# Moving a weight fold, a weight split and the quantisation scales between the stages of a four-layer kernel

### What does this kernel compute?

```
x = x + tanh(g_xattn[l]) * xattn_l(layernorm(x), ctx)      l = 0..3
x = x + tanh(g_ffn[l])   * ffn_l(layernorm(x))

xattn_l: q = x Wq, k = ctx Wk, v = ctx Wv; softmax(q k^T * scale) v; Wo, bo
         l = 0: 8 heads of 64;  l = 1: 16 heads of 8, with bq, bk, bv;
         l = 2, 3: 16 heads of 64
ffn_0:   two of 8 experts per BATCH, picked from the mean token:
         gelu(x Wd + bd) * weight, then Wu, bu          (bottleneck 64)
ffn_1:   two of 8 experts per TOKEN: (silu(x Wg) * x Wu) Wdown
ffn_2:   the same with gates from a softmax and two shared experts
ffn_3:   activations and weights rounded to 8-bit integers with a scale,
         (silu(x Wg) * x Wu) Wdown                      (352 wide)
```

### What does the change do?

- Layer 1's fold moves from MoE 0's gating into layer 0's last turns. TensorE forms the keys at turn 31 (`keys1`) and eight heads of N at each of turns 33 and 34 (`values1`), in place of the dummies there; ScalarE evacuates them at turns 32 to 35. The value weights come transposed from the host (`wvT1`, one more load among the small ones, two fewer in layer 1's weights), and GpSimd spreads them over the heads at turns 25 and 27. The bias row is added to one head only.
- The gating stands alone, with 4, 14 and 6 dummy matmuls between its parts. ScalarE runs a gelu on a constant before the loop (`table`).
- GpSimd and VectorE load four picks with one register load.
- The split of MoE 1's weights goes into the last eight tiles of layer 1, 256 columns a tile.
- The quantisation scales move into the first group of MoE 1, spread over experts 0 to 6.

```diff
@@ pool, attention step @@
+                    if a.l == 0 and isinstance(t, int) and t in (25, 27):
+                        pool.wait_ge(s.small_loaded, SMALL)
+                        half, heads = (kvm_a, slice(0, 8)) if t == 25 else (kvm_b, slice(8, 16))
+                        pool.tensor_tensor(half[:, :, :], wvT1[:, :].unsqueeze(1).to_broadcast([P, 8, DC + 1]),
+                                           hmask[:, heads].unsqueeze(2).to_broadcast([P, 8, DC + 1]), ALU.mult).then_inc(s.kvm_made, 1)
...
+                    if a.l == 1 and isinstance(t, int) and 24 <= t < 32:
+                        n = t - 24
+                        cols = slice(256 * n, 256 * n + 256)
+                        pool.wait_ge(s.f1_loaded, 64)
+                        split(w_high[:, cols], w_low[:, cols], moe1[:, 0:2, :, :].rearrange("p a e n -> p (a e n)")[:, cols], s.w_split, 2 * n)
@@ pool, MoE 0 @@
-            for b in range(BATCHES):
-                for k in range(2):
-                    e = pool.value_load(picks0[0:1, k, b:b + 1], min_val=0, max_val=EXPERTS - 1)
-                    ins = pool.tensor_copy(wd_sel[:, b, BN * k:BN * k + BN], wd_all[:, ds(e * BN, BN)])
-                ins.then_inc(s.wd_made, 1)
-            pool.wait_ge(s.f1_loaded, 64)
-            split(w_high[:, 0:2 * EXPERTS * P], w_low[:, 0:2 * EXPERTS * P], moe1[:, 0:2, :, :].rearrange("p a e n -> p (a e n)"), s.w_split, 0)
+            picked = [pool.alloc_register(f"down_pick{n}") for n in range(4)]
+            for b in range(0, BATCHES, 2):
+                pool.load(picked, picks0[0:1, b:b + 2, :].rearrange("p b k -> p (b k)"))
+                for n in range(4):
+                    e = pool.snap(picked[n], min_val=0, max_val=EXPERTS - 1)
+                    ins = pool.tensor_copy(wd_sel[:, b + n // 2, BN * (n % 2):BN * (n % 2) + BN], wd_all[:, ds(e * BN, BN)])
+                    if n % 2:
+                        ins.then_inc(s.wd_made, 1)
@@ scalar @@
+            def keys1(q):
+                act.wait_ge(s.kT_done, q + 1)
+                act.activation(kT[:, BANK * q:BANK * q + BANK], S[0][:, BANK * q:BANK * q + BANK], ACT.Copy).then_inc(s.m_evac, 1)
+            def values1(q):
+                a1 = ATTN[1]
+                act.wait_ge(s.mn_done, a1.mn0 + q + 1)
+                by_parity = N[0:a1.K, 8 * q:8 * q + 8, :].rearrange("p (c e) d -> p e c d", e=2)
+                for e in range(2):
+                    ins = act.activation(by_parity[:, e, :, :], n1_banks[q][e][0:a1.K, :].rearrange("p (c d) -> p c d", d=D),
+                                         ACT.Identity, scale=tg[0:a1.K, 1:2])
+                ins.then_inc(s.n_evac, 1)
...
+                    if a.l == 0 and isinstance(t, int):
+                        if t in (32, 33):
+                            keys1(t - 32)
+                        if t in (34, 35):
+                            values1(t - 34)
...
+            act.activation(table[:, :], eps[:, :], ACT.Gelu).then_inc(s.table_warm, 1)
@@ vector @@
-                dve.tensor_scalar(add_row[:, :], bo_in[:, a.l, :], tg[:, a.l:a.l + 1], 1.0 / a.H, ALU.mult, ALU.mult).then_inc(s.add_row_made, 1)
+                dve.tensor_scalar(add_row[:, :], bo_in[:, a.l, :], tg[:, a.l:a.l + 1], 1.0 if a.small else 1.0 / a.H, ALU.mult, ALU.mult).then_inc(s.add_row_made, 1)
...
-                    dve.tensor_tensor(row, row, bias, ALU.add).then_inc(s.add_row_made, 1)
+                    dve.tensor_tensor(row[:, 0, :], row[:, 0, :], add_row[DC:DC + 1, :], ALU.add).then_inc(s.add_row_made, 1)
...
             def up_weights(b):
+                if b % 2 == 0:
+                    dve.load(picked, picks0[0:1, b:b + 2, :].rearrange("p b k -> p (b k)"))
                 for k in range(2):
                     rows = slice(BN * k, BN * k + BN)
-                    e = dve.value_load(picks0[0:1, k, b:b + 1], min_val=0, max_val=EXPERTS - 1)
+                    e = dve.snap(picked[2 * (b % 2) + k], min_val=0, max_val=EXPERTS - 1)
...
                     gather(K0 + e, 0, e)
+                    if l == 1:
+                        weight_scales(e)
@@ tensor @@
+            def keys1():
+                K = DC + 1
+                pe.wait_ge(s.attn_w_loaded, W_LOADS[1])
+                for q in range(2):
+                    mm(S[0][:, BANK * q:BANK * q + BANK], wk_in[0:K, 0:P], ctxT[0:K, BANK * q:BANK * q + BANK]).then_inc(s.kT_done, 1)
+            def values1(q):
+                K = DC + 1
+                pe.wait_ge(s.kvm_made, q + 1)
+                if q == 1:
+                    pe.wait_ge(s.m_evac, ATTN[1].mn0 + 1)
+                for h in range(8):
+                    cols = slice(P * (h // 2), P * (h // 2) + P)
+                    ins = mm(n1_banks[q][h % 2][0:K, cols], (kvm_a, kvm_b)[q][:, h, :], wo_in[:, 0:P])
+                ins.then_inc(s.mn_done, 1)
...
                         pe.wait_ge(s.sub_done, a.tile0 + TILES - 1)
-                        keep_busy(WARM_DRAIN, S[0])
+                        if a.l == 0 and t == 31:
+                            keys1()
+                        elif a.l == 0 and t in (33, 34):
+                            values1(t - 33)
+                        else:
+                            keep_busy(WARM_DRAIN, S[0][:, 0:P] if a.l else S[1][:, 0:P])
...
+            pe.wait_ge(s.n_evac, ATTN[2].mn0)
+            keep_busy(WARM_POOLED, S[1])
             pe.wait_ge(s.route_step, ROUTE["pooled"])
             mm(OX[0:16, 0:8], pooled[:, :], gwT[:, 0, :]).then_inc(s.f0_logits, 1)
+            keep_busy(WARM_PICKS, S[1])
+            pe.wait_ge(s.route_step, ROUTE["picked0"])
...
+            pe.wait_ge(s.f0_idx, 1)
+            pe.wait_ge(s.m_evac, ATTN[2].mn0)
+            keep_busy(WARM_COLUMNS, S[1])
             pe.wait_ge(s.f0_cols_evac, 1)
...
+WARM_POOLED, WARM_PICKS, WARM_COLUMNS = 4, 14, 6
```

More of the change, by code:

```diff
@@ L149, in __init__ @@
         self.f0_cols_evac = sem("f0_cols_evac")
+        self.table_warm = sem("table_warm")
         self.wd_made = sem("wd_made")
@@ L306, in flamingo_program @@
         bq_scaled = sb("bq_scaled", [P, 1])
-        kvm = arena[:, 0:16 * (DC + 1)].rearrange("p (h k) -> p h k", h=16)
+        wvT1 = sb("wvT1", [P, DC + 1])
+        table = sb("table", [P, 1])
+        kvm_a = arena[:, 10368:10368 + 8 * (DC + 1)].rearrange("p (h k) -> p h k", h=8)
+        kvm_b = arena[:, 11392:11392 + 8 * (DC + 1)].rearrange("p (h k) -> p h k", h=8)
         kT = M[:, 0:8, :].rearrange("p h d -> p (h d)")
@@ L448, in _ @@
             load(bq_in[:, :], io["L1_xattn_bq"].rearrange("(p a) -> p a", a=1), s.small_loaded)
+            load(wvT1[:, :], io["L1_v_T"], s.small_loaded)
             load(router_b[:, :], io["L1_ffn_router_b"].partition_broadcast(P), s.small_loaded)
@@ L664, in gates, with prep @@
                 act.wait_ge(s.tg_made, 1)
-            def prep(a, between=None, columns=None):
+            def prep(a, between=None):
                 K = a.K
@@ L674, in prep @@
                     between()
-                if a.small:
-                    for q in range(2):
-                        act.wait_ge(s.kT_done, q + 1)
-                        act.activation(kT[:, BANK * q:BANK * q + BANK], S[0][:, BANK * q:BANK * q + BANK], ACT.Copy).then_inc(s.m_evac, 1)
-                if columns:
-                    columns()
                 for q in range(a.H // 8):
@@ L683, in prep @@
                                                         (N, n_banks[q], s.n_evac, ACT.Identity, tg[0:K, a.l:a.l + 1])):
-                        if out is M and a.small:
-                            continue
                         act.wait_ge(s.m_done if out is M else s.mn_done, (a.md0 if out is M else a.mn0) + q + 1)
@@ L1133, in bct, with weight_scales @@
                 return v.unsqueeze(2).to_broadcast([P, TILES, 8])
+            q = link(dve, s.q_step, [0])
+            def weight_scales(e):
+                if e == 0:
+                    dve.wait_ge(s.f3_loaded, 80)
+                    dve.wait_ge(s.sig_exp, 1)
+                    q(dve.tensor_reduce(q_max[:, 0:6], q_in[:, 0:2, :, :].rearrange("p a c d -> p (a c) d"), AX.X, ALU.max, apply_absolute_value=True))
+                if e == 2:
+                    q(dve.tensor_reduce(q_max[:, 6:7], q_in[:, 2, :, :].rearrange("p c d -> p (c d)"), AX.X, ALU.max, apply_absolute_value=True))
+                if e == 4:
+                    for n in (2, 5):
+                        q(dve.memset(q_max[96:P, n:n + 1], 1.0))
+                    q(dve.tensor_scalar(q_max[:, 0:7], q_max[:, 0:7], 1.0 / QMAX, None, ALU.mult))
+                if e == 5:
+                    q(dve.reciprocal(q_inv[:, 0:7], q_max[:, 0:7]))
+                    q(dve.tensor_scalar(row_d[:, :], ident[:, :], q_max[:, 6:7], tg[:, 7:8], ALU.mult, ALU.mult))
+                if e == 6:
+                    q(dve.tensor_scalar(sig[:, :], sig[:, :], 1.0, None, ALU.add))
+                    q(dve.reciprocal(sig[:, :], sig[:, :]))
```

(32 more changed lines are left out.)

80 lines of the change are left out of this document (19 added, 61 removed).

### What did one profiled run look like?

How to read it: one execution, slowest core, us unless ns; L and a number is a source line. 1 busy time by engine, 2 the same in 40 slices (tenths; PEclk the granted TensorE clock), 3 DMA queues, 4 the chain that set the end, 5 groups by cost and what they waited for, 6 DMA issues and landing times.

```text
span 1360.3 us, 26028 instructions
## 1 busy us (share of the span) xinstructions
PE 1258.5 (93%) x7459; PEld 920.7 (68%) x7459; DVE 1048.9 (77%) x2367; ACT 616.0 (45%) x1286; POOL 559.2 (41%) x991
## 2 busy tenths in 40 slices
PE   7999798999998899999999997999999999999853
PEld 5666554666666788886677676888887666666612
DVE  3999654899997677777777776777777888888777
ACT  3555322555554422225555554422222555555475
POOL 2666332666665111214444553000001666666413
PEclk8999866999999899999999999899999999999975
DMA  8100020000000200000000000000000000000002
GB/s 231 30 0 1 1 55 0 1 1 0 0 1 1 55 1 0 0 1 1 1 0 0 0 1 1 1 1 0 0 0 1 1 1 0 0 0 1 1 0 62
DMA packets 24322, 15.36 MB, mean 11 GB/s; under 512 B 3706, under 2 KB 23044, under 8 KB 24260
## 3 DMA queue, kind: packets, MB, share of 16 engines
q1 hardware_dynamic: 24260, 14.59, 4.0%
HBM read 12.49 MB, written 2.10 MB: 11 GB/s over the span
## 4 chain that ended last, share of the span: by engine, by line
PE 74%; DVE 5%; ACT 4%; issue 4%; POOL 2%; ACTq 0%; DVEq 0%; POOLq 0%
PE S L1298 29%; PE OX L1298 14%; PE PT L1298 12%; PE GV L1298 12%; PE PT L1461 5%; ACT pT L753 1%; PE OX L1409 1%; POOL arena L553 1%; PE OX L1412 1%; ACT moe_flat L869 1%; DVE zsum L986 1%; DVE arena L1241 0%; ACT arena L733 0%; PE S L1632 0%; DVE xn L951 0%
## 5 line engine op out<-in xcount | busy, mean ns | idle before, releaser
L553 POOL TENSOR_TENSOR arena<-arena,zinv 128x1024 f32<-128x1024 f32 (+1 forms) x128 | 215.7, 1686 | 78.6 <-DVE zinv L990 78.4
L1298 PEld LDWEIGHTS OX<-arena,pT 128*128 128x128 f32 x1792 | 210.3, 192 | 55.7 <-issue 33.4
L1298 PE MATMUL OX<-arena,pT 128*128 128x128 f32 x1792 | 230.8, 281 | 9.6 <-ACT pT L753 6.9
L807 ACT ACTIVATE arena<-S 128x512 f32<-128x512 f32 x144 | 86.0, 597 | 237.7 <-PE S L1298 237.7
L970 DVE TENSOR_REDUCE nmax<-S 128x16 f32<-128x1024 f32 (+1 forms) x128 | 139.7, 1091 | 45.9 <-PE S L1298 38.4
L1141 DVE TENSOR_TENSOR arena<-S,arena 128x512 f32<-128x512 f32 x144 | 99.5, 691 | 88.4 <-ACT arena L807 85.1
L1149 DVE SCALAR_TENSOR_TENSOR x<-PT,gate,x 128x128 f32 (+1 forms) x576 | 160.9, 342 | 2.2 <-PE PT L1298 2.2
L1298 PE MATMUL S<-arena,xT 128*128 (+1 forms) x320 | 160.4, 599 | 1.1 <-ACT arena L733 0.8
L525 POOL TENSOR_TENSOR rstd<-mv,eps 128x1 f32<-128x1 f32 x128 | 24.3, 190 | 321.7 <-DVE mv L972 321.6
L979 DVE TENSOR_TENSOR arena<-S,nmax 128x1024 f32<-128x1024 f32 (+1 forms) x128 | 138.1, 1079 | 0.0
L986 DVE TENSOR_REDUCE zsum<-arena 128x16 f32<-128x1024 f32 (+1 forms) x128 | 137.5, 1074 | 0.0
(11 more groups left out here) (255 smaller groups left out, 2209.4 us busy)
## 6 DMA issues: line engine op xcount, KB each, us to landing
x<-in_x SPq DMA_DIRECT2D x4, 512.0 KB, 7.3
out<-x SPq DMA_DIRECT2D x8, 256.0 KB, 2.3
moe_flat<-in_L_ffn_w SPq DMA_DIRECT2D x3, 512.0 KB, 5.8
arena<-in_L_xattn_Wq SPq DMA_DIRECT2D x2, 512.0 KB
wo_in<-in_L_xattn_Wo SPq DMA_DIRECT2D x2, 512.0 KB
moe_flat<-in_L_up_T SPq DMA_DIRECT2D x2, 256.0 KB
moe<-in_L_ffn_we_gate SPq DMA_DIRECT2D x1, 512.0 KB, 4.3
moe<-in_L_ffn_we_up SPq DMA_DIRECT2D x1, 512.0 KB, 5.3
```

What stands on the lines that cost most here:

```text
L553: pool.tensor_tensor(pr, pr, z, ALU.mult).then_inc(s.probs_done, 1)
L807: act.activation(silu[:, e % 2, :], S[0][:, BANK * (e % 2):BANK * (e % 2) + BANK], ACT.Silu).then_inc(s.silu_done, 1)
L1298: return pe.matmul(out, lhsT, rhs, start=start, stop=stop)
```

### How fast was the old version?

| | us |
|---|---|
| median of three runs | 1358.92 |
| the profiled execution, its own time | 1362.28 |
| its span, first to last instruction | 1360.3 |
| TensorE busy | 1258.5 |
| VectorE busy | 1048.9 |
| ScalarE busy | 616.0 |
| GpSimd busy | 559.2 |
| mean granted TensorE clock | 0.950 |

### What happened to the run time?

The edit saved 1.3% of the run time.

The changed kernel takes 1342.22 us (median of 4 runs, 1340.24 to 1344.25) against 1358.83 us (4 runs, 1358.7 to 1365.25): ratio 0.9872, 95% interval 0.9839 to 0.9905. 1341 us was forecast. The profiled execution took 1344.25 us, 18.0 us less than that of before; its span is 1342.5 us.

A forecast was written before the change was run, and what follows sets the result against it. TensorE, busy in 93% of the span, was taken as the bound, at half clock in MoE 0. Gains of 20.0 us less 1.0, 0.6 and 0.5 gave 17.9 off 1358.9: 1341 us, range 1334 to 1353.

The forecast's parts named there:

- Part 1: Fold moved into layer 0's last steps: first up product 1.9 us earlier, first down product another 0.8 us.
- part 5: Start and GpSimd's masks: one more load costs 0.6 us, two mask products in steps 25 and 27 cost 0.5 us.
- The dummies: Dummy matmuls around layer 0's gating: they fill the stretch where TensorE was busy 0.97 of 3 us, keeping the clock up.
- Rival 3: Clock falls before or inside MoE 0 and stays down: 15.4 us lost, 1356 us; chance 0.14.
- Part 2: MoE 0 without scales at full clock, 1.70 us a batch: gains of 1.9, 14.3 and 1.1 us.
- part 3: Expert split in layer 1's last eight tiles: costs 1 us, between 0 and 6.4.
- VectorE's picks: MoE 0: one load for four picks takes 1.4 us a batch (1.15 to 1.98); one load per pick 2.0, which would bind.
- The opening: Layer 1's opening beside batches 12 to 15: clock falls in its gap, so it costs what it did before.
- Rival 1: Clock also holds through layer 1's opening: 4 us more gained, 1337 us; chance 0.14.
- The rule on the shared port: Layer 1's last eight tiles: sixteen small split operations could hold up normalisations, making the sum 6.4 us poorer instead of 1.
- The rule on the clock's return: MoE 0: full rate returns after some microseconds busy, a clock fall costing 2 to 3 us; not used for pricing.
- Part 4: Quantisation scales, about 3 us of VectorE work, over five experts of MoE 1's first group: costs 0, between 0 and 3 us.

The follow-up runs named there:

- experiment 5: Kernel before with scales, split and register loads changed, but the fold left behind the logits and no dummies: ratio 0.9855.
- experiment 2: Kernel after without the 4 + 14 + 6 dummy matmuls between layer 0's last step and the first up product: ratio 0.9848.
- experiment 3: Kernel after with one register load per expert pick on VectorE and GpSimd: five runs at 1345.3 to 1346.2 us, five at 1361.7 to 1366.7.
- experiment 4: Kernel after with MoE 1's weight split back in MoE 0, out of layer 1's last eight tiles: ratio 0.9959, ten runs at 1352.7 to 1359.7 us.
- experiment 1: Kernel before with only the quantisation scales moved into MoE 1's first group: ratio 0.9938, 1354.7 us beside 1362.8.
- experiment 7: MoE 0's bias product in 128 rows, timing only: in the kernel before 0.9909, with the split back in MoE 0 0.9847, with one load per pick 0.9881.
- experiment 6: Kernel after with 17 dummy matmuls in layer 1's opening: ratio 0.9817, 1337.7 us beside the kernel after's 1343.7.
- the second execution: The unchanged kernel after, profiled once more: 69.30 us from layer 0's end to layer 1's tile 0, against 70.80 in the first.
- The kernel after again: The kernel after, unchanged, run again on another chip against the kernel before: ratio 0.9859.
- experiment 9: Kernel after with eleven opening dummies, key products behind the normalisation, earlier logits without dummies ahead, mask products at step ends: ratio 0.9797, 1333.2 us.
- experiment 8: Kernel after with GpSimd's key product in layer 1's opening waiting until VectorE's normalisation is done: ratio 0.9859.
- experiment 7's last variant: Kernel after with one register load per pick and MoE 0's bias product in 128 rows: ratio 0.9881, four runs at 1341.1 to 1347.1 us.
- experiment 7's other two: MoE 0's bias product in 128 rows, in the kernel before (ratio 0.9909) and in the kernel after with the split back in MoE 0 (0.9847).

### Why was the prediction right, point by point?

- **Part 1, the fold: right in place, net too high.** I had first up product 168.4 and first down product 170.3 us; they came at 169.04 and 170.87. The logits came 0.9 us late (162.30 against 161.4): the dummies wait for ScalarE's last value evacuation, which I had ending at 160.4 and which ended at 161.1 us, behind tile 31's. Much of the delay was there before the values began: step 33's transposition came at 155.85 us, not 154.9, with the mask products (part 5) in front of it. Keys on tile 31's chain: 1.28 us against 1.4. Layer 0 pays 0.4 us more around its tiles 1 to 3, in every execution with the fold in it; why is open. But experiment 5 reaches a first down product at 172.42 us without the fold, 0.6 us before, although its layer 0 started 1.0 us later than before's: 1.6 of the 2.75 us booked here came without the fold. There the clock dipped from 162.6 to 166.1 us, in before from 161.6 to 168.4; how much of the 1.6 us that is was not taken apart. The fold's own balance is 2.6 won, 2.7 paid, by experiments 2 and 5.
- **The dummies:** I held them for what keeps the clock up. In the gating they do (0.39 of 3 us busy without them, and it falls), but the time does not depend on it, because the up products bring it back. Rival 3, "one gap costs all batches behind it", was wrong for this gap and right for one inside MoE 0 (experiments 3 and 4).
- **Part 2, MoE 0: right.** 1.70 us a batch to the hundredth, as read from two batches at full clock; scores 19.3 us earlier against the 20.0 less the 1.1 of part 5. Without the stall of the scales the clock did not fall there (experiment 1), though a stall alone doesn't always drop it (experiment 7). The split's effect on a pick I had called "harmless at half clock", and did not say that at full clock it is not. Experiment 4 prices that: 12 to 14 us, booked under part 2 and dependent on part 3.
- **VectorE's picks:** 1.4 us a batch was taken. With picks of 0.57 and an addition of 0.42 us VectorE is idle 0.60 to 0.79 us in each batch, so it needs about 1.1, the low end. For one load per pick I had 2.0 us in series, "which would bind"; it is 1.55 (the lines in experiment 3), which wouldn't have bound at 1.70. The joint load was needed elsewhere: without it GpSimd's head binds, and half of the runs lose the clock.
- **The opening: right.** A dip to 0.50 was forecast and came (194.7 us). Rival 1 priced the clock held at 4 us; experiment 6 gave 4.5. What I missed is the second dip at 212 us. Between the scores at 204.32 us and layer 1's first tile 2.2 of the 19.3 us are lost; the second execution, without that dip, is 1.5 us shorter over the passage.
- **Part 3, the splits in layer 1: mis-sized.** I took 1 us, and the pair of profiled executions seemed to agree: 200.42 us from tile 0 to tile 31 against 199.22. It is not the splits. The kernel after again and experiments 2, 5, 6 and 9, all with them, take 199.21 to 199.23. The first execution had a dip of the clock at 416 us (0.59 in the last row of the first fence; in the second execution 1.00), which came to 1.2 us by coincidence. The other executions with such a dip before layer 1's tile 31 fit: 200.5 and 200.6 us with the splits (experiment 8 and experiment 7's last variant), 200.5 us without them (experiment 7's other two). Measured: 0. A pair costs 0.40 + 0.73 us a tile (397 and 729 ns for 256 columns), not the 0.8 of an eighth, and still hides.
- **The rule on the shared port** (the Trainium skill, "SBUF — State Buffer", "Who interferes with whom"), that VectorE and GpSimd share a port pair which one of them holds for a whole instruction: the runs agree with it where the pieces are large (5.21 us beside 4.51; 1.92 beside 1.90), and the 6.4 us that it would have made of part 3 did not come.
- **The rule on the clock's return** (the Trainium skill, "TensorE: Matmul & The Clock Gate", "Part 1: The HAM clock gate"), that the full rate comes back with activity: I held the row of 33 us against it. It holds here with up products (experiment 2), scores, and 128-row products (3.4 and 6.8 us after the fall); with MoE 0's 8-row products in the mix it did not in 23, 33 and 37 us of full activity.
- **Part 4, scales in MoE 1:** 0 taken; TensorE's products of the first group stay 2.27 to 2.28 us apart: 0.
- **Part 5:** the added load costs 0.1 us in the pair, not 0.6 (VectorE's wait for it is 5.9 instead of 5.8 us; in the kernel after again it is 7.2, so one pair can't settle it). The two mask products cost 0.43 us each on the chain, 0.86 together, against 0.5; at the end of the step (experiment 9) 0.2.

The sum of 17.9 us was met (17.8 by the spans) partly by luck, by errors that cancel: the fold 2 to 3 us too good, the load and the splits 1.5 us too dear, and two later dips of the clock (212 and 416 us) that stood in no term. The stretch behind layer 1's tile 31 stood in none either, and came 1.9 us shorter: MoE 1 up to layer 2's tile 0 took 0.6 us less, what lies behind layer 2's tile 31 took 2.5 less (520.7 against 523.3), and layer 2 itself 1.2 more. All other executions, those of experiments 1 and 7 among them, have 520.4 to 521.2 us in that last stretch, so it is this execution of before that was long there; why is open. By the medians the change is worth 16.6 us. How far a single pair can be trusted for such terms shows in the medians: the kernel after had 1342.2 and 1343.7 us on two chips, before 1358.8 and 1364.3.

### What carries over to other kernels?

Where TensorE is fully busy at half rate, look for the last gap before it and for all stalls behind that gap: here a second one (the split) stood ready to drop the clock again, and either edit alone, the scales (experiment 1) or all but the split (experiment 4), gave less than half. Judge an edit of 1 us by several executions, tile by tile; one dip of the clock is as large. A move that pays in front of a wait what it saves behind it should be summed over both sides before it is booked.

### What was unexpected of the hardware?

- TensorE at 0.50 and busy 23.00 of 23 us, 33.00 of 33 and 37.00 of 37 us did not get its clock back; with one product of three changed from 8 to 128 rows it did in 6.8 us. Whether it is the rows, the weight load that goes with them (busy 3.55 of 4 us there, 13.24 of 23 here), or the broadcast operands that went with the same edit, these runs do not separate. The ends of products in a trace are modelled, so a TensorE shown busy all the time may still have had short gaps between 8-row products.
- One and the same kernel, with gaps of 0.6 us three in a row, takes 1345 us in half of its runs and 1364 in the others; the profiled one of these lost its clock there. And the longest stall is not what decides: the clock fell at waits of 1.26 us (experiment 8) and 1.85 us (before) and stayed through one of 2.44 us (experiment 7).
- The bias product of 8 rows, read through broadcast operands, is dearer than a plain one of 128 rows: its successor follows 0.62 us after it, behind the other 0.43 us, and the batch around it takes 1.70 instead of 1.31 us. A bias product padded to 128 rows that keeps the result was not tried.
